# First norm's sums on ScalarE, groups picked by search and replacement, last slots' rows loaded from the chip's memory

## What was changed

Three things. The statistics of the first norm, from the second batch entry on, are taken on ScalarE: a copy with an accumulated sum, then a square of the difference from the mean with an accumulated sum; GpSimd makes the mean, the variance and the root. The three best groups are found by an 8-element maximum search and a replacement instead of comparing all groups with all. At the end, 62 of the 64 last-slot rows are loaded once experts 0 to 61 are added, and the other two come straight from `rows`, each when it is ready; the zeroing of `last_out` moves ahead of `wlod(EXP - 1, 1)`.

```diff
@@ sync
-            sp.wait_ge(S["added"], 32 * EXP)
+            sp.wait_ge(S["added"], 32 * (EXP - 2))
             sp.wait_ge(S["last_zero"], 1)
             for t in range(NT):
-                sp.dma_start(last_out[t * EXP:(t + 1) * EXP, t, :], y_dram[LAST_ROW:DUMP_ROW, :]).then_inc(S["fin_last"], 16)
+                sp.dma_start(last_out[t * EXP:(t + 1) * EXP - 2, t, :], y_dram[LAST_ROW:DUMP_ROW - 2, :]).then_inc(S["fin_last"], 16)
+            for s in range(2):
+                sp.wait_ge(S["rows_done"], EXP - 1 + s)
+                for t in range(NT):
+                    n = (t + 1) * EXP - 2 + s
+                    sp.dma_start(last_out[n:n + 1, t, :], rows[1][(s + 1) * SB - 1:(s + 1) * SB, 2, :]).then_inc(S["fin_last"], 16)
+            sp.wait_ge(S["added"], 32 * EXP)
@@ gpsimd
+            def norm_first(n, k):
+
+                pool.wait_ge(S["xsum_ready"], n)
+                hold(pool)
+                nc.gpsimd.tensor_scalar(nmean1[:, :], xsum[:, :], -1.0 / D, None, ALU.mult).then_inc(S["nmean1_ready"], 1)
+                pool.wait_ge(S["xsq_ready"], n)
+                hold(pool)
+                nc.gpsimd.tensor_scalar(ve[:, :], xsq[:, :], 1.0 / D, EPS, ALU.mult, ALU.add).then_inc(S["pool_step"], 1)
+                pool.wait_ge(S["pool_step"], 8 + 2 * k + 1)
+                nc.gpsimd.tensor_tensor(rstd1[:, :], ve[:, :], mhalf[:, :], ALU.pow).then_inc(S["pool_step"], 1)
+                pool.wait_ge(S["pool_step"], 8 + 2 * k + 2)
+                nc.gpsimd.tensor_tensor(shift1[:, :], nmean1[:, :], rstd1[:, :], ALU.mult).then_inc(S["rstd1_ready"], 1)
...
                 if not is_last(i):
-                    norm(mv1, rstd1, shift1, "stat1", "rstd1_ready", i + 1, 2 * i + 1)
+                    norm_first(i + 1, 2 * i + 1)
@@ scalar
+            def first_sums(n):
+
+                act.wait_ge(S["x_in"], 16 * (n + 1))
+                hold(act)
+                for t in range(NT):
+                    c = nc.scalar.activation(kn[:, t, :], xall[:, bass.ds(NT * n + t, 1), :].rearrange("p a d -> p (a d)"),
+                                             ACT.Copy, accum_out=xsum[:, t:t + 1])
+                c.then_inc(S["xsum_ready"], 1)
+
+            def first_squares(n):
+                act.wait_ge(S["nmean1_ready"], n)
+                hold(act)
+                for t in range(NT):
+                    c = nc.scalar.activation(kn[:, t, :], xall[:, bass.ds(NT * n + t, 1), :].rearrange("p a d -> p (a d)"),
+                                             ACT.Square, bias=nmean1[:, t:t + 1], accum_out=xsq[:, t:t + 1])
+                c.then_inc(S["xsq_ready"], 1)
...
                 nc.scalar.activation(e2b[:, :, 1:PAD], e2b[:, :, 1:PAD], ACT.Exp).then_inc(S["inject_ready"], 1)
+                if not last:
+                    if any_yet(16 * i):
+                        act.wait_ge(S["h_out"], 16 * i)
+                    act.wait_ge(S["k_tr"], i + 1)
+                    first_sums(i + 1)
                 if some:
                     softmax_exp(i - 1)
                 if has_two_before(i):
                     token_numbers(i - 2)
 
+                if not last:
+                    first_squares(i + 1)
                 act.wait_ge(S["d3_ready"], i + 1)
@@ vector
-            def group_compare(j):
+            def group_order(j):
 
                 dve.wait_ge(S["route_step"], ROUTE_STEPS * j + 3)
-                V.tensor_tensor(ggt[:], each(gm[:, :, :], GROUPS), own(gm, GROUPS), ALU.is_gt)
-                V.tensor_tensor(geq[:], each(gm[:, :, :], GROUPS), own(gm, GROUPS), ALU.is_equal).then_inc(S["route_step"], 1)
+                hold(dve)
+                for t in range(NT):
+                    r = V.max(g8[:, t, :], gm[:, t, 0:GROUPS])
+                r.then_inc(S["route_step"], 1)
...
+            def group_bounds(j):
                 dve.wait_ge(S["route_step"], ROUTE_STEPS * j + 4)
-                V.tensor_tensor(geq[:], geq[:], tri[:, :, :].unsqueeze(1).to_broadcast([P, NT, GROUPS, GROUPS]), ALU.mult).then_inc(S["route_step"], 1)
+                V.tensor_copy(g8[:, :, TOPG:GROUPS], gm[:, :, GROUPS:2 * GROUPS - TOPG]).then_inc(S["route_step"], 1)
...
+            def group_taken(j):
+
+                for t in range(NT):
+                    dve.wait_ge(S["route_step"], ROUTE_STEPS * j + 5 + t)
+                    hold(dve)
+                    V.match_replace(out=gleft[:, t, :], in_to_replace=g8[:, t, :], in_values=gm[:, t, :],
+                                    imm_value=-8.0).then_inc(S["route_step"], 1)
...
-                V.tensor_scalar(gcnt[:, :, :], gcnt[:, :, :], float(TOPG), None, ALU.is_lt).then_inc(S["route_step"], 1)
+                V.tensor_scalar(gcnt[:, :, :], gleft[:, :, 0:GROUPS], -7.0, None, ALU.is_lt).then_inc(S["route_step"], 1)
...
-                if not last:
-                    dve.wait_ge(S["x_in"], 16 * (i + 2))
-                    hold(dve)
-                    bn_stats(i + 1, 0)
-                    bn_stats(i + 1, 1).then_inc(S["stats_step"], 1)
                 route(row_maximum)
-                if not last:
-                    aggregate(mv1, "stat1", 2 * i + 2)
...
             hidden_low_rest(PAIRS - 1)
+            V.memset(last_out, 0.0).then_inc(S["last_zero"], 1)
             wlod(EXP - 1, 1)
-            V.memset(last_out, 0.0).then_inc(S["last_zero"], 1)
@@ tensor
-            pe.wait_ge(S["fin_last"], 16 * NT)
+            pe.wait_ge(S["fin_last"], 16 * 3 * NT)
```

More of the change, by code:

```diff
@@ L111, in build @@
         st6 = sbf("st6", [P, NT, 6])
+        xsum = sbf("xsum", [P, NT])
+        xsq = sbf("xsq", [P, NT])
+        nmean1 = sbf("nmean1", [P, NT])
         mv1 = sbf("mv1", [P, NT, 2])
@@ L127, in build @@
         iota_c = sbf("iota_c", [P, CAP], BF16)
-        tri = sbf("tri", [P, GROUPS, GROUPS])
         pid1 = sbf("pid1", [P, 1])
@@ L135, in build @@
         ex = sbf("ex", [P, NT, EXP])
-        gm = sbf("gm", [P, NT, GROUPS])
-        ggt = sbf("ggt", [P, NT, GROUPS, GROUPS])
-        geq = sbf("geq", [P, NT, GROUPS, GROUPS])
+        gm = sbf("gm", [P, NT, 2 * GROUPS - TOPG])
+        g8 = sbf("g8", [P, NT, GROUPS])
+        gleft = sbf("gleft", [P, NT, 2 * GROUPS - TOPG])
         gcnt = sbf("gcnt", [P, NT, GROUPS])
@@ L242, in build @@
             wkv_step route_step stats_step held relu_done
-            stat1 rstd1_ready kn_ready k_tr kb_ready pp_ready d1_ready d2_ready d3_ready decay_ready inject_ready injv_ready
+            stat1 xsum_ready nmean1_ready xsq_ready rstd1_ready kn_ready k_tr kb_ready pp_ready d1_ready d2_ready d3_ready decay_ready inject_ready injv_ready
             a_ready x_ready den_ready vb_done n_done z_done t_ready ln_ready r0_ready yT_ready y_tr ctx_in
@@ L421, in _ @@
             nc.gpsimd.memset(ones[:, :], float(EXP)).then_inc(S["pool_step"], 1)
-            nc.gpsimd.memset(tri[:, :, :], 1.0).then_inc(S["pool_step"], 1)
             nc.gpsimd.memset(last_slot[:, :], 0.0).then_inc(S["pool_step"], 1)
@@ L430, in _ @@
             nc.gpsimd.memset(mone[:, :], -1.0).then_inc(S["pool_step"], 1)
-            pool.wait_ge(S["pool_step"], 9)
+            pool.wait_ge(S["pool_step"], 8)
             nc.gpsimd.affine_select(out=ident[:, :], in_=ident[:, :], compare_op=ALU.not_equal, fill=1.0, base=0,
@@ L436, in _ @@
                                     pattern=[[1, P]], channel_multiplier=-1)
-            nc.gpsimd.affine_select(out=tri[:, :, :], in_=tri[:, :, :], compare_op=ALU.is_gt, fill=0.0, base=0,
-                                    pattern=[[1, GROUPS], [-1, GROUPS]], channel_multiplier=0)
             for n, row in enumerate((SB - 1, P - 1)):
@@ L463, in norm @@
                 nc.gpsimd.tensor_tensor(ve[:, :], mv[:, :, 1], eps_t[:, :], ALU.add).then_inc(S["pool_step"], 1)
-                pool.wait_ge(S["pool_step"], 9 + 2 * k + 1)
+                pool.wait_ge(S["pool_step"], 8 + 2 * k + 1)
                 nc.gpsimd.tensor_tensor(rstd[:, :], ve[:, :], mhalf[:, :], ALU.pow).then_inc(S["pool_step"], 1)
-                pool.wait_ge(S["pool_step"], 9 + 2 * k + 2)
+                pool.wait_ge(S["pool_step"], 8 + 2 * k + 2)
                 nc.gpsimd.tensor_tensor(shift[:, :], nmean[:, :], rstd[:, :], ALU.mult).then_inc(S[ready], 1)
             norm(mv1, rstd1, shift1, "stat1", "rstd1_ready", 0, 0)
+            def norm_first(n, k):
[5 more added lines that the diff above has]
+                nc.gpsimd.tensor_scalar(ve[:, :], xsq[:, :], 1.0 / D, EPS, ALU.mult, ALU.add).then_inc(S["pool_step"], 1)
+                pool.wait_ge(S["pool_step"], 8 + 2 * k + 1)
+                nc.gpsimd.tensor_tensor(rstd1[:, :], ve[:, :], mhalf[:, :], ALU.pow).then_inc(S["pool_step"], 1)
+                pool.wait_ge(S["pool_step"], 8 + 2 * k + 2)
+                nc.gpsimd.tensor_tensor(shift1[:, :], nmean1[:, :], rstd1[:, :], ALU.mult).then_inc(S["rstd1_ready"], 1)
             for r in range(TOK, ROWS, P):
@@ L682, in step @@
                 if not last:
-                    if any_yet(16 * i):
```

(21 more changed lines are left out.)

## The program it belongs to

```python
x = x + wkv(time_decay, time_first, layernorm(x), ctx)
h = layernorm(x)
scores = softmax(h @ gate_weight.T)
group_scores = scores.reshape(T, 8, 8).max(axis=-1)
_, gidx = top_k(group_scores, 3)
...
topk_w, topk_i = top_k(where(smask > 0, scores, 0.0), 6)
slot = topk_i * 192 + minimum(pos, 191)
...
out = (silu(buf @ Wg.T) * (buf @ Wu.T)) @ Wd.T
y = sum(out[slot] * topk_w) + shared(h)
x = x + y
```

## Baseline

| | |
|---|---|
| time, median of 3 runs | 1133.78 us (1133.47 to 1134.12) |
| profiled execution | 1132.72 us, span 1131.1 us |
| TensorE busy | 1013.2 us (90%) |
| VectorE busy | 901.7 us (80%) |
| ScalarE busy | 733.1 us (65%) |
| GpSimd busy | 550.6 us (49%) |
| mean granted clock of TensorE | 0.963 |
| chain that ended last | PE 68%, DVE 13%, issue 7%, POOL 5%, ACT 4%, DMA 1% |

### Profiler output for the unedited kernel

The page is one execution under the profiler, slowest core; times in us unless marked ns, Lnnn a source line. Parts: engine busy times, 40 slices in busy tenths (PEclk is TensorE's granted clock), DMA queues, the critical chain, the costliest instruction groups (busy, mean ns, idle before and its releaser), DMA issues.

```text
span 1131.1 us, 19552 instructions
## 1 busy us (share of the span) xinstructions
PE 1013.2 (90%) x6055; PEld 921.3 (81%) x6055; DVE 901.7 (80%) x1428; ACT 733.1 (65%) x1147; POOL 550.6 (49%) x623
## 2 busy tenths in 40 slices
PE   0478889889988799999999999999999999999955
PEld 0367787778777699999999999999999999999942
DVE  6889999999965568887887888788788878878733
ACT  2636556564643468877777787777778778877720
POOL 5544454544223325455455546554754655556340
PEclk9988898899899899999999999999999999999997
DMA  8113323222233769999999999999999999998638
GB/s 299 58 39 84 87 67 84 76 78 56 66 101 134 255 209 263 278 267 275 272 271 278 265 277 270 272 273 270 275 268 270 273 275 270 276 276 265 135 60 314
DMA packets 85052, 231.42 MB, mean 205 GB/s; under 512 B 11424, under 2 KB 11552, under 8 KB 84896
## 3 DMA queue, kind: packets, MB, share of 16 engines
q1 hardware_dynamic: 58688, 168.85, 44.9%
q0 software_dynamic: 26336, 62.23, 25.5%
HBM read 188.22 MB, written 39.67 MB: 201 GB/s over the span
## 4 chain that ended last, share of the span: by engine, by line
PE 68%; DVE 13%; issue 7%; POOL 5%; ACT 4%; DMA 1%; DVEq 0%; POOLq 0%; SPq 0%; ACTq 0%
PE bank L1520 22%; PE bank L1533 15%; PE bank L1562 11%; PE bank L1564 8%; PE bank L1510 2%; PE bank L1384 2%; POOL rstd L465 2%; DVE pp L1058 2%; PE bank L1601 1%; PE bank L1399 1%; PE bank L1542 1%; PE bank L1511 1%; POOL nmean L462 1%; DVE e2b L1061 1%; DVE d L1063 1%
## 5 line engine op out<-in xcount | busy, mean ns | idle before, releaser
L561 POOL DMA_INDIRECT y_rows<-rows,si x128 | 224.0, 1750 | 288.6 <-issue 192.2
L1520 PE MATMUL bank<-whi_gu,xp 128*128 128x352 f32 x1024 | 263.0, 329 | 0.0
L1192 DVE TENSOR_TENSOR wlo_gu<-raw_gu,whi_gu 128x1408 fp32r<-128x1408 f32 x126 | 203.8, 1618 | 31.4 <-ACT whi_gu L737 31.4
L1520 PEld LDWEIGHTS bank<-whi_gu,xp 128*128 128x128 f32 x1024 | 182.0, 190 | 0.0
L737 ACT ACTIVATE whi_gu<-raw_gu 128x1408 fp32r<-128x1408 f32 x126 | 170.2, 1377 | 0.8
L1533 PE MATMUL bank<-whi_gu,xp 128*128 128x352 f32 x512 | 165.6, 326 | 3.0 <-DVE xp L1270 3.0
L1520 PE MATMUL bank<-wlo_gu,xp 128*128 128x352 f32 x512 | 165.8, 324 | 0.0
L1533 PE MATMUL bank<-wlo_gu,xp 128*128 128x352 f32 x512 | 165.3, 324 | 0.0
L1562 PE MATMUL bank<-whi_d,hp 128*128 128x512 f32 (+1 forms) x384 | 155.8, 406 | 2.1 <-DVE rows L1308 2.1
L547 POOL DMA_INDIRECT xg<-hx_rows,gi x96 | 103.7, 1080 | 49.8 <-POOL gi L543 28.1
L1384 PE MATMUL bank<-hT_hi,sgu_hi 128*128 128x256 f32 x352 | 105.3, 299 | 11.0 <-DVE th L882 10.4
(11 more groups left out here) (220 smaller groups left out, 2506.0 us busy)
## 6 DMA issues: line engine op xcount, KB each, us to landing
raw_gu<-in_wgu SPq DMA_DIRECT2D x126, 704.0 KB, 5.6
raw_d<-in_wd SPq DMA_DIRECT2D x64, 512.0 KB, 4.3
raw_d<-in_wd SPq DMA_DIRECT2D x64, 192.0 KB, 5.4
xall<-in_x SPq DMA_DIRECT2D x8, 512.0 KB, 4.2
v<-in_ctxv SPq DMA_DIRECT2D x8, 512.0 KB, 3.7
xall<-in_ctxt POOLq DMA_DIRECT2D x8, 512.0 KB, 5.6
hx_rows<-kn SPq DMA_DIRECT2D x8, 512.0 KB, 2.8
y_rows<-xall SPq DMA_DIRECT2D x8, 512.0 KB, 3.7
```

Of the source, the lines that this page charges most:

```text
L561: pool.indirect_dma_start(out=y_dram[:, :], out_offset=bass.IndirectOffsetOnAxis(ap=si[s][h][:, :], axis=0), in_=from_rows, in_offset=None ...
L1192: V.tensor_tensor(wlo_gu[s][:, n * k:n * (k + 1), :], raw_of(e, s)[:, n * k:n * (k + 1), :], whi_gu[s][:, n * k:n * (k + 1), :].bitcast(F3 ...
L1520: r = mm(GA[:, q, 0:M], part_a(xp[of], P, k, s, half), w[s][:, k, q * M:(q + 1) * M], start=(k == 0 and n == 0), stop=(k == DC - 1 and n = ...
```

## Forecast, written ahead of the run

The expert loop, TensorE's, was to stay; middle front steps were bound by ScalarE waiting for GpSimd's shift. 1133.8 - 1.5 (first two steps) - 1.0 (last step, last routing) - 1.3 (end) = 1130.0 us, range 1127.0 to 1134.2.

## On the chip

Change in run time: -0.49%.

The kernel after takes 1127.68 us (median of 6 runs, 1127.04 to 1129.82), the kernel before 1133.62 us beside it. The ratio is 0.9951, 95% interval 0.9941 to 0.9961, so about 5.6 us less.

A forecast was written before the change was run, and what follows sets the result against it.

The forecast's parts named there:

- What bounds a middle step: Middle front steps: the wait ending last at the gate product is ScalarE's, held 3.16 us by GpSimd's shift; VectorE idles 0.76 us.
- The middle steps, "likeliest nothing": Middle steps of the front: between 0.3 us won and 1.0 us lost per step, likeliest no change.
- ScalarE's sums are ready 4.6 us after it: Middle step: two squares of about 0.8 us each bring ScalarE's sums to 4.6 us after VectorE's old statistics start.
- the 4 to 5 us set for GpSimd's last three operations: Middle step: GpSimd's three remaining small operations take 4 to 5 us together, apparently waiting for VectorE's long operations.
- the forecast of 8.5 to 9.8: Middle step: ScalarE's normalise starts 8.5 to 9.8 us after VectorE's old statistics start, against 8.8 before.
- The first two steps, 1.5 us won: First two front steps, which have no token numbers: about 1.5 us won.
- its way to end slower: GpSimd's operations each catch one more long VectorE operation: 1 us lost in five middle steps, 1136.5 us; slower 0.14.
- The last step and the last routing, 1.0 us won by the group search: Last front step and last routing, where the group search is on VectorE's path: about 0.5 us won in each.
- the 0.5 us that the search was to save each time: Group search: estimated to save roughly 0.5 us against four or five comparison pieces of 0.29 us.
- The end, 1.3 us won: Kernel end: two reloads taking 1.15 us ahead of the output rows move away, about 1.3 us won.

The follow-up runs named there:

- e2b: Not a run: a buffer in the step 0 profile, read with e1b by VectorE's scan at 21.78 (line L1122).

## Review

### Why the time fell, and where the prediction was wrong

The main cause: in the middle steps of the front, ScalarE applies the first norm when GpSimd has made its shift. GpSimd's operations on two elements used to start right behind VectorE's two scans, and each was held until a long VectorE operation ended: 6.9 us for four. The change hands the mean over ahead of the first scan, where it takes 0.23 us, and the variance 0.9 us later than before, so that of the last three only the variance meets a scan: 2.7 us for these three. So the first norm is applied 1.37 us sooner in each of the five middle steps, 6.9 us in all. The five steps fell by 7.3 us together, from 39.6 to 38.1 us on average, and the end by 1.4 us. The profiled span fell by only 5.2 us, because the rest was lost elsewhere.

Three runs show it. With the norm's statistics put back on VectorE, and the other two parts of the change kept, the ratio to before was 0.9998. With the same VectorE work, but the statistics taken about 5 us earlier, so that GpSimd runs ahead of the scans, it was 0.9937, and the five steps fell by 5.4 us. And 0.81 us of further VectorE work, added to the kernel after where VectorE pauses in a middle step, cost nothing (0.9950 against 0.9951). So 5.3 of the 7.3 us come without any relief of VectorE. The other 2.0 us seem to need the 1.5 us of statistics that VectorE no longer takes: with these on VectorE but early, its pause was gone and the five steps took 192.7 us, against 190.7 after. No run tests that by itself.

Point by point, the prediction:

- **What bounds a middle step** was right: ScalarE's chain through the shift, and not VectorE. VectorE still stands idle 0.79 us at the product of the shared expert's gate and up parts, as it did 0.76 us before.
- **The middle steps, "likeliest nothing"**: wrong, and the largest miss. The forecast went from the end of VectorE's work on the low part of h (what is left of h beside its rounded high part). That ScalarE's sums are ready 4.6 us after it was right (GpSimd took them up 4.64 us after it). The failed step is the 4 to 5 us set for GpSimd's last three operations: they took 2.7 us. The prediction suspected VectorE's long operations, but did not look at which of them would run then. The second scan ends 5.9 us after the low part of h, and the variance ends with it; the root gets in 0.03 us ahead of the next sum, and only the shift waits again. Normalise came at 7.45 us, outside the forecast of 8.5 to 9.8 (its terms add up to 8.6 to 9.6). Behind normalise the five steps won only 0.5 us in all: one VectorE operation now begins ahead of GpSimd's subtraction and takes 1.23 us in each step, where it took 1.57, 1.57 and 1.72 us in three of the five, and one step lost 0.7 us.
- **The first two steps, 1.5 us won**: wrong in sign, 2.2 us lost. In step 0 the first of the two scans starts 1.4 us sooner in the step, as VectorE's statistics no longer stand ahead of it, and both now meet GpSimd's earlier work. That GpSimd catches more of VectorE's long operations is what the prediction had named as its way to end slower, but for the middle steps. This is step 0 after the change, from the timelines:

```profile
21.78 2.30 DVE L1122 TENSOR_TENSOR_SCAN bb<-e1b,e2b 128x1028 f32<-128x1028 f32 x1
21.91 3.00 POOL L517 TENSOR_SCALAR d<-d 128x1024 f32<-128x1024 f32 x1 [9.47 <-DVE d L1106]
24.97 1.29 POOL L510 DMA_DIRECT2D xall<-in_ctxt  x1
26.02 2.30 DVE L1127 TENSOR_TENSOR_SCAN aa<-e1b,e2bv 128x1028 f32<-128x1028 f32 x1
26.34 2.00 POOL L480 TENSOR_SCALAR nmean<-xsum 128x2 f32<-128x2 f32 x1
28.46 0.72 ACT L673 ACTIVATE kn<-xall,nmean 128x512 f32<-128x512 f32 x1 [5.57 <-POOL nmean L480]
```

  GpSimd's bound (a minimum and a maximum on 128x1024 elements) took 3.00 us where it had taken 1.04, the mean took 2.00 us beside the second scan, and ScalarE waited 5.6 us for the mean before it could square. It applied the norm 2.2 us later in the step than before. With the statistics taken earlier on VectorE, the same two steps took 67.6 us, against 70.0 after and 67.8 before.
- **The last step and the last routing, 1.0 us won by the group search**: wrong. The failed step is the 0.5 us that the search was to save each time: from the group maxima to the kept scores a middle step took 2.02 us before (228.23 to 230.25) and 1.98 us after, the last routing 2.03 and 1.88 us, the last step 2.03 and 2.27 us. The new pieces take 0.09 to 0.32 us, but each waits for the one before, and between some of them 0.15 us pass. That the stretch became 0.5 us longer (96.3 against 95.8 us) goes with TensorE's granted clock, not with the search. Where that was 0.98 from 300 to 372 us, as before, the stretch with the new search took 95.5 us (norm put back on VectorE) and 95.6 us (more VectorE work), 0.2 to 0.3 us less than before. In the kernel after it was 0.95; with the statistics taken earlier on VectorE, and with one more ScalarE pass, it was 0.93, and the stretch took 97.1 and 97.7 us. In the kernel after the clock stood at 0.50, the lower of its two levels (1.2 of 2.4 GHz), from 324 to 328 us, in the shared down projection, where it was 1.00 before: VectorE handed over the last low part of h 4.4 us earlier than before, but TensorE began the next matmuls only 2.6 us earlier. Why the clock fell there is not shown.
- **The end, 1.3 us won**: right, 1.4 us measured (31.8 to 30.4; 30.4 to 31.0 in the four further runs), by the two reloads that no longer stand ahead of the output rows.

The forecast total of 1130.0 us came close by luck, because the misses partly cancel: 7.3 us won where nothing was forecast, 2.7 us lost where 2.5 us of gain was forecast.

The Trainium skill, page "SBUF — State Buffer", section "SBUF: two separate sides", says that VectorE instructions with two inputs in SBUF and GpSimd instructions that read SBUF share one pair of ports under an exclusive lock, which whoever starts first keeps for the whole instruction. The trace agrees in what it does to GpSimd (2.08 us on two elements beside a scan, 0.20 us without one). In the other direction it agrees for GpSimd's bound and not for its root on two elements, as the last section shows.

### What to carry to other kernels

When a tiny GpSimd operation shows 1 to 3 us, lay its end beside the ends of VectorE's operations: if they meet, its price is set by where it is handed over, and moving the hand-over (here by taking the statistics a few microseconds earlier) was worth about as much as moving the work (0.9937 against 0.9951 of the time before). Cost such a chain by the VectorE operations that will run at that moment, not by its old mean durations. And a sequence of pieces of 0.1 to 0.3 us that wait for each other got hardly shorter here by smaller pieces (2.02 to 1.98 us). When a stretch changes by a few tenths of a microsecond, compare its granted clock in both profiles before the change gets the blame.

### What the runs showed of the hardware that was not expected

A hand-over a few tenths of a microsecond earlier or later decides whether a tiny GpSimd operation takes 0.2 or 2.1 us. In step 0 the mean of the second norm took 0.20 us before the change, starting at 42.33, ahead of VectorE's scan at 42.48. After the change it starts at 44.98, behind the scan at 44.81, and takes 2.09 us. With the norm put back it starts at 42.95 behind the scan at 42.78, and takes 2.10 us. ScalarE then applies that norm 4.84 us after the scan's start, where it was 3.68 us before, VectorE waits 1.18 us for a part of the shared weights that ScalarE converts behind it, and step 1 takes 1 us longer than before although its order of work is nearly the same.

What was seen in the other direction depends on the GpSimd operation. GpSimd's bound of 1.04 us stretched a VectorE operation beside it to 1.06 us, which takes 0.28 us a moment later. GpSimd's root on two elements, 0.72 us long, held nothing: begun 0.03 us ahead of VectorE's sum of 1024 elements, it left that at 1.24 us, where it takes 1.22 elsewhere, and a scan that began 0.32 us into such a root (199.02 and 199.34 in the kernel after) took its usual 2.29 us. Why the root holds nothing is not shown.
